# Scoring four heads at a time in float32, without stacks, with the mask of the transposed scores added by TensorE

## What was changed

The projections of q, k, v and of the attention's output are single float32 products instead of three float32r ones, with no split of x, context or those weights. The stacks are gone: a head's 16 rows are scored where the projection leaves them, in 32-row groups that each hold two heads; two copies of k exist, each with the other head's rows zeroed (`keys`, by a scale of 0 or 1 per partition), so that a product over 32 rows is one head's score. Four heads are scored by four products in four row groups. Each head has a bank of its own in S and in ST; two banks are emptied by one instruction pair. The negated maxima are written to columns 0, 32, 64 and 96 of a 128-column tile, transposed, copied to SBUF by ScalarE and added to ST by four products with one row (`ones_row`) instead of by a DMA. The causal mask of ST is added by TensorE. The projections of batch 1 stand among the steps of batch 0's attention, the loads of wk, wq, wv, ab and wb are issued by ScalarE's queue, and the router uses VectorE's `max` and `max_index`. The feed-forward products are the same.

```diff
@@ module level @@
-    ("k", 0), ("xT", 0), ("half", 0, "q"), ("q", 0), ("lo", 0, "q"), ("k", 1), ("half", 0, "v"), ("v", 0),
...
+def attention_steps():
+    fill_in = {
+        ("S", 0): [("v", 0, 1), ("k", 1)],
+        ("S", 1): [("xT", 1)],
+        ("S", 2): [("q", 1)],
+        ("S", 3): [("v", 1, 0), ("v", 1, 1)],
+        ("AV", 3): [("oT", 0, 0), ("oT", 0, 1)],
+        ("ST", 5): [("nT", 0)],
+        ("S", 7): [("wo", 0)],
+        ("ST", 7): [("x2T", 0), ("lga", 0)],
+    }
+    out = []
+    def put(step):
+        out.append(step)
+        out.extend(fill_in.get(step, ()))
+    put(("S", 0))
+    for n in range(NG):
+        if n + 1 < NG:
+            put(("S", n + 1))
+        put(("mT", n))
+        if n > 0:
+            put(("AV", n - 1))
+        put(("ST", n))
+    put(("AV", NG - 1))
+    return out
 STEPS = [
+    ("k", 0), ("xT", 0), ("v", 0, 0), ("q", 0), *attention_steps(),
+    ("base", 0, 0), ("oT", 1, 0), ("oT", 1, 1), ("base", 0, 1), ("nT", 1), ("base", 0, 2), ("wo", 1), ("base", 0, 3),
+    ("aT", 0), ("up1", 0, 0), ("up1", 0, 1), ("up2", 0, 0), ("up1", 0, 2), ("up2", 0, 1), ("down", 0, 0),
+    ("x2T", 1), ("lga", 1), ("up1", 0, 3), ("up2", 0, 2), ("down", 0, 1), ("up2", 0, 3), ("base", 1, 0), ("down", 0, 2),
...
@@ SyncE @@
-            for kind, part in (("k", 0), ("k", 1), ("q", 0), ("q", 1)):
-                stack(sp, stacked[0], kind, 0, 0, part)
-            stack_max(0, 0)
...
+            sp.dma_start(xin[:, 0:T, :], x_rows[0]).then_inc(x_loaded[0], 16)
+            sp.dma_start(cin[:, :, 0:SEQ], c_cols[0]).then_inc(c_loaded[0], 16)
...
@@ TensorE: projections, one float32 product where three float32r products stood @@
+            def project(dst, lhs, rhs, first):
+                for i in range(DK):
+                    last = mm(dst, lhs(i), rhs(i), start=first and i == 0, stop=True, skip_group_check=True)
+                return last
-                products(ps[:, half * SEQ:(half + 1) * SEQ], *operands[half], DK, half == 0, with_hi)
-                        last = products(ps[:, i * SEQ:(i + 1) * SEQ], *operands[i], DK, False, with_lo)
...
@@ TensorE: scores, transposed scores @@
-                            rows = slice(64 * m, 64 * m + SROWS)
-                            mm(ps_of(both[m])[:, n * width:(n + 1) * width], q_stack[b][rows, 4 * i + j, q0:q0 + P],
-                               k_stack[b][rows, 4 * i + j, 0:width], start=(n == 0), stop=False, skip_group_check=True)
...
+            def scores(n):
+                b, g = divmod(n, GROUPS)
+                m, a = divmod(g, PER_SLOT)
+                q, k = q_sb[b], k_sb[b][a]
+                if g == 0:
+                    wait_taken(pe, ("q", b))
+                if g == 0:
+                    pe.wait_ge(k_copied[b], 1)
+                if g == 1:
+                    wait_taken(pe, ("k", b))
+                for t in (1, 0):
+                    for j in range(SLOTS):
+                        fill = ("S", n, j // 2)
+                        if t == 1 and j % 2 == 0:
+                            wait_free(pe, fill)
+                        rows = slice(SLOT * j, SLOT * (j + 1))
+                        dst = score_banks(fill)[:, j % 2, P:EDGE] if t == 1 else score_banks(fill)[:, j % 2, 0:P]
+                        mm(dst, q[rows, m, t * P:(t + 1) * P], k[rows, m, 0:(t + 1) * P], start=(t == 1), stop=False,
+                           skip_group_check=True)
+                for j in range(SLOTS):
+                    fill = ("S", n, j // 2)
+                    edge = score_banks(fill)[:, j % 2, :].rearrange("p (n w) -> p n w", w=P)[:, 0:3:2, :]
+                    last = mm(edge, ident_b[:], causal[:].to_broadcast([P, T, P]), start=False, stop=True, skip_group_check=True)
+                    if j % 2 == 1:
+                        last.then_inc(full_sem(fill), 1)
+            def transposed_scores(n):
+                b, g = divmod(n, GROUPS)
+                m, a = divmod(g, PER_SLOT)
+                q, k, row = q_sb[b], k_sb[b][a], max_row[n % ROW_SLOTS]
+                for kt in range(T):
+                    for j in range(SLOTS):
+                        fill = ("ST", n, j // 2)
+                        if kt == 0 and j % 2 == 0:
+                            wait_free(pe, fill)
+                        rows = slice(SLOT * j, SLOT * (j + 1))
+                        dst = score_banks(fill)[:, j % 2, 0:SEQ] if kt == 0 else score_banks(fill)[:, j % 2, SEQ:EDGE]
+                        mm(dst, k[rows, m, kt * P:(kt + 1) * P], q[rows, m, kt * P:SEQ], start=(kt == 0), stop=False,
+                           skip_group_check=True)
+                for j in range(SLOTS):
+                    edge = score_banks(("ST", n, j // 2))[:, j % 2, :].rearrange("p (n w) -> p n w", w=P)[:, 0:3:2, :]
+                    mm(edge, ident_b[:], causal_T[:].to_broadcast([P, T, P]), start=False, stop=False, skip_group_check=True)
+                wait_taken(pe, ("mT", n))
+                for kt in range(T):
+                    for j in range(SLOTS):
+                        fill = ("ST", n, j // 2)
+                        r = SLOT * j
+                        dst = score_banks(fill)[:, j % 2, 0:SEQ] if kt == 0 else score_banks(fill)[:, j % 2, SEQ:EDGE]
+                        last = mm(dst, ones_row[r:r + 1, :], row[r:r + 1, kt * P:SEQ], start=False, stop=True, skip_group_check=True)
+                        if kt == T - 1 and j % 2 == 1:
+                            last.then_inc(full_sem(fill), 1)
...
@@ ScalarE @@
+            def keys(b, a):
+                fill = ("k", b)
+                if a == 0:
+                    wait_full(act, fill)
+                    act.wait_ge(own_half_set, 1)
+                ins = nc.scalar.activation(k_sb[b][a][:], halves(ps_of(fill)), ACT.Copy, scale=own_half[:, a:a + 1])
+                ins.then_inc(taken_sem(fill) if a == PER_SLOT - 1 else k_copied[b], 1)
...
+            def exps(n):
+                if n >= PROB_SLOTS:
+                    wait_full(act, ("AV", n - PROB_SLOTS))
+                for half in range(2):
+                    fill = ("ST", n, half)
+                    wait_full(act, fill)
+                    nc.scalar.activation(probs[:, n % PROB_SLOTS, 2 * half:2 * half + 2, :], score_banks(fill)[:, :, 0:EDGE], ACT.Exp,
+                                         scale=SCALE).then_inc(taken_sem(fill), 1)
...
@@ VectorE @@
+            def group_max(n):
+                if n >= 2:
+                    wait_full(dve, ("mT", n - 2))
+                for half in range(2):
+                    fill = ("S", n, half)
+                    wait_full(dve, fill)
+                    ps = score_banks(fill)
+                    at = slice(2 * half * SLOT, 2 * (half + 1) * SLOT, SLOT)
+                    v.tensor_reduce(maxima[n % 2][:, 0, at], ps[:, :, 0:P], AX.X, ALU.max, negate=True)
+                    v.tensor_reduce(maxima[n % 2][:, 1, at], ps[:, :, P:EDGE], AX.X, ALU.max, negate=True).then_inc(taken_sem(fill), 1)
...
@@ GpSimd @@
-                        p_.affine_select(out=blk, in_=blk, pattern=[[0, n], [1, P]], compare_op=ALU.is_ge, fill=0.0,
-                                         base=0, channel_multiplier=-1).then_inc(masked, 1)
+            p_.affine_select(out=causal_T[:, 0, :], in_=causal_T[:, 0, :], pattern=[[1, P]], compare_op=ALU.is_ge, fill=MASKED,
+                             base=0, channel_multiplier=-1).then_inc(pool_step, 1)
```

More of the change, by code:

```diff
@@ L100, in bank_of @@
[L100 to L113, removed]
@@ L116, in order_of @@
[L116 to L125, removed]
-    if kind == "base":
[L127 to L150, removed]
+WARM_UP = 10
@@ new lines, with fills_of, place_fills @@
+DOWN_BANKS = ((4,), (3, 6))
+def fills_of(step):
+    kind = step[0]
+    if kind in ("S", "ST"):
+        return [(kind, step[1], half) for half in range(2)]
+    if kind == "v":
+        return [("v", step[1])]
+    if kind == "base":
+        return [("up1", step[1], step[2])]
+    if kind == "down":
+        return [("result", step[1], k) for k in range(len(DOWN_BANKS[step[1]]))]
+    return [step]
+def place_fills():
+    where, number, before = {}, {}, {}
+    count, held = [0] * 8, [None] * 8
+    pair, side = 1, 0
+    for step in STEPS:
+        for fill in fills_of(step):
+            if fill in where:
+                continue
+            kind = fill[0]
+            if kind in ("S", "ST"):
+                banks = (2 * pair, 2 * pair + 1)
+                pair = (pair + 1) % 3
+            elif fill in SINGLE:
+                banks = (SINGLE[fill],)
+            elif kind in ("up1", "up2"):
+                banks = (UP_BANKS[fill[1]][fill[2]],)
+            elif kind == "result":
+                banks = (DOWN_BANKS[fill[1]][fill[2]],)
+            else:
+                banks = (6 + side,)
+                side = 1 - side
+            where[fill] = banks
+            count[banks[0]] += 1
+            number[fill] = count[banks[0]]
```

(179 more changed lines are left out.)

937 lines of the change are left out of this document (319 added, 618 removed), and 12 rows, old and new, of the table STEPS.

## What the kernel has to compute

```python
xq = (q @ wq.T).reshape(bsz, seqlen, 16, 16).transpose(0, 2, 1, 3)      # q = layernorm(x), k = v = ctx
...
scores = jnp.einsum('bhqd,bhkd->bhqk', xq, xk) / math.sqrt(HEAD_DIM)
scores = jnp.where(causal[None, None], scores, -jnp.inf)
attn = jax.nn.softmax(scores.astype(jnp.float32), axis=-1)
out = jnp.einsum('bhqk,bhkd->bhqd', attn, xv)
...
x = x + jnp.tanh(g_xattn[0]) * (out @ wo.T)
...
inter = h @ wi.T + bi + (h @ lora_A[e].T) @ lora_B[e].T                  # h = layernorm(x), e: the two best of 8
out = out + gate[..., None] * (jax.nn.relu(inter) @ wo.T + bo)
...
x = x + jnp.tanh(g_ffn[0]) * out                                         # x is 16 x 256 x 256, FF is 1024
```

## Baseline

| | |
|---|---|
| median of 3 runs | 130.12 us (129.4 to 130.28) |
| the profiled execution: its span on the slowest core | 129.7 us (cores 119.9 to 129.7) |
| TensorE busy, share of the span | 107.6 us, 83% |
| VectorE | 72.2 us, 56% |
| ScalarE | 46.8 us, 36% |
| GpSimd | 44.1 us, 34% |
| chain that ended last | PE 62%, DMA 15%, DVE 12%, ACT 4%, SPq 3%, issue 2% |

### One profiled run, no edit

One profiled execution on the slowest core, in us unless ns is written; L12 is line 12 of the kernel. 1 busy time (PEld: TensorE's weight loads), 2 busy tenths in 40 slices (PEclk: granted clock), 3 DMA queues, 4 the chain that ended last, 5 costly groups with the idle time before them and its releaser, 6 DMA issues.

```text
span 129.7 us, 2093 instructions; the slowest of 8 cores (119.9 to 129.7 us)
## 1 busy us (share of the span) xinstructions
PE 107.6 (83%) x767; PEld 84.9 (65%) x767; DVE 72.2 (56%) x193; ACT 46.8 (36%) x93; POOL 44.1 (34%) x57
## 2 busy tenths in 40 slices
PE   6657936939770999978789779999999999999991
PEld 2156925833340665545458436998999999999981
DVE  1659995208653365070043832386689899965362
ACT  3136611333000083456648433011356320256500
POOL 7143991008500046626232089100005613005500
PEclk9967997685555555595965875579999999999999
DMA  3994899999999004610000000000000000002002
GB/s 82 201 281 143 142 129 136 239 222 111 131 136 207 6 1 144 190 33 12 3 0 8 0 0 0 0 5 0 0 0 0 5 0 0 3 5 81 0 0 81
DMA packets 8298, 8.87 MB, mean 68 GB/s; under 512 B 1344, under 2 KB 7712, under 8 KB 8288
## 3 DMA queue, kind: packets, MB, share of 16 engines
q1 hardware_dynamic: 8000, 7.95, 30.2%
q0 software_dynamic: 288, 0.79, 4.4%
HBM read 5.00 MB, written 0.52 MB: 43 GB/s over the span
## 4 chain that ended last, share of the span: by engine, by line
PE 62%; DMA 15%; DVE 12%; ACT 4%; SPq 3%; issue 2%; POOL 0%; DVEq 0%
PE bank L425 28%; DMA q_stack<-a_lo 11%; PE bank L445 9%; PE bank L568 8%; PE bank L550 5%; DMA cin<-in_ctxT 4%; DVE xn L779 4%; PE bank L524 3%; PE bank L528 3%; SPq L348 2%; PE bank L579 2%; DVE neg_max L889 2%; PE bank L499 1%; ACT early L693 1%; DVE h_lo L785 1%
## 5 line engine op out<-in xcount | busy, mean ns | idle before, releaser
L889 DVE TENSOR_REDUCE neg_max<-bank 128x2 f32<-128x512 f32 (+1 forms) x24 | 15.4, 686 | 17.5 <-PE bank L528 17.5
L982 POOL TENSOR_SCALAR_AFFINE_SELECT early<-early 128x256 f32<-128x256 f32 (+1 forms) x24 | 11.3, 482 | 29.1 <-ACT early L693 28.5
L987 POOL TENSOR_TENSOR h_lo<-late,h_hi 128x512 fp32r<-128x512 f32 x7 | 9.5, 1353 | 32.6 <-DVE h_hi L934 32.6
L717 ACT ACTIVATE late<-bank,bi_sb 128x256 f32<-128x256 f32 x32 | 12.9, 473 | 17.3 <-PE bank L425 16.5
L693 ACT ACTIVATE early<-bank 128x512 f32<-128x512 f32 x24 | 13.0, 594 | 14.3 <-PE bank L550 14.3
L524 PE MATMUL bank<-k_stack,q_stack 48*128 48x128 f32 (+1 forms) x64 | 10.2, 438 | 7.1 <-DMA q_stack<-a_lo 3.1
L524 PEld LDWEIGHTS bank<-k_stack,q_stack 48*128 48x128 f32 x64 | 7.7, 304 | 11.4 <-issue 10.3
L568 PE MATMUL bank<-early,v_ones 128*32 128x128 f32 (+1 forms) x128 | 10.9, 509 | 0.8 <-POOL early L982 0.8
L550 PE MATMUL bank<-q_stack,k_stack 49*128 49x256 f32 (+1 forms) x64 | 8.6, 376 | 1.7 <-ACT early L693 1.7
L550 PEld LDWEIGHTS bank<-q_stack,k_stack 49*128 49x128 f32 x64 | 6.0, 241 | 6.1 <-issue 6.1
L425 PE MATMUL bank<-a_hi,wb_hi 128*128 128x256 f32 x32 | 9.2, 286 | 0.3 <-DVE a_lo L924 0.3
(11 more groups left out here) (150 smaller groups left out, 249.4 us busy)
## 6 DMA issues: line engine op xcount, KB each, us to landing
late<-in_wiT SPq DMA_DIRECT2D x2, 512.0 KB, 11.9
late<-in_w2T SPq DMA_DIRECT2D x1, 1024.0 KB, 5.7
xin<-in_x SPq DMA_DIRECT2D x2, 256.0 KB, 5.0
cin<-in_ctxT SPq DMA_DIRECT2D x2, 256.0 KB, 6.1
k_stack<-a_hi SPq DMA_DIRECT2D x4, 128.0 KB, 13.6
q_stack<-a_hi SPq DMA_DIRECT2D x4, 128.0 KB, 13.0
late<-in_bT SPq DMA_DIRECT2D x1, 512.0 KB, 14.4
out<-late SPq DMA_DIRECT2D x4, 128.0 KB, 1.8
```

The lines of the kernel that those rows point to most:

```text
L717: last = nc.scalar.activation(dst[:, i, :], ps[:, i * SEQ:(i + 1) * SEQ], ACT.Relu, bias=bi_sb[:, c:c + 1])
L889: v.tensor_reduce(neg_max[:, b, i, m, h0:h0 + n, min(part, 1)], ps_of(fill)[:].rearrange("p (n w) -> p n w", w=width), AX.X, ALU.max, nega ...
L982: p_.affine_select(out=blk, in_=blk, pattern=[[0, n], [1, P]], compare_op=ALU.is_ge, fill=0.0, base=0, channel_multiplier=-1).then_inc(mas ...
L987: p_.tensor_tensor(h_lo[:, slots_of(n), :], hidden[:, n % HSLOTS], h_hi[:, slots_of(n), :], ALU.subtract).then_inc(h_ready, 1)
```

## Timing with the edit

Slower: a run takes 5.2% more time than it did.

The changed kernel takes 137.18 us (median of 5 runs, 136.15 to 137.37) against 130.28 us before (5 runs): 1.052 times the time, 95% interval 1.044 to 1.060. It is slower by 6.9 us where 121 us were forecast. The profiled execution has a span of 135.3 us on its slowest core, core 2. In some executions the cores of one die show a lower granted clock than the others and the time is longer; ratios use the other executions alone, and where all five were such (the mask alone back on GpSimd), there is no ratio and the stages are read on the undisturbed die.

A forecast was written before the change was run, and what follows sets the result against it. TensorE was taken to bound the kernel from about 42 us on. Terms: 17 + 40 + 12 + 5 + 5 = 79 us, plus 43.5 and 1, gives 123.5; a better clock made it 121 us, range 111 to 134.

The forecast's parts named there:

- The first scores start at 17 us instead of 28: Kernel start: layer norm 0 ends at 10.9 us, about 6 us of work follows, so batch 0's scores start 11 us earlier.
- A group of four heads costs about 5 us, 8 groups 40: Attention: S, ST, AV at 1.4 us, two masks, maxima: 7.1 us at the lower clock, about 5 at 0.7.
- 18 float32 products at 0.48 us: Between attention groups: 256-column products, each four times a float32r one's 0.12 us; 8.6 us, 12 at clock 0.7.
- Attention ends at 79 us: End of attention: 17 + 40 + 12 + 5 + 5 us, where feed-forward products started at 86.25 us before.
- 5 us of stalls: Attention: TensorE waits on maxima, banks and layer norm 2, put at 5 us.
- The last 43.5 us stay, plus 1: Feed-forward part: unchanged from 86.25 to 129.7 us, plus 1 us for more of batch 1's projection and routing.
- Denser work lifts the clock beyond 0.7: TensorE's clock: denser work lifts it somewhat, so 121 us was taken instead of 123.5.
- row groups of 32 that do not overlap: Attention: S and ST cost 3 us instead of 1.4, adding about 18 us, kernel 139 us; chance of slower overall 0.20.
- The mask moved to TensorE: Attention: two masks a group on TensorE, each 1.0 us at the lower clock.

## Review

### Why the prediction was wrong

Forecast were 121 us (111 to 134), faster; measured were 137.2 us, slower by 6.9 us than the 130.3 us of before. The main cause: from 61 us on TensorE stands idle in stretches of 0.8 to 2.5 us, waiting for chains of other engines that nothing covers, and its clock falls to half (granted clock 0.50 to 0.52) from 66 to 80 us and from 97.5 to 107.5 us. With 30 products of zeros put into four of these gaps and no useful instruction placed differently, the clock stayed at 1.00 there and the kernel took 129.6 us, 7.6 us less; beside the kernel before it was then 0.7% slower, where the changed kernel was 5.2% slower. The gaps themselves are the second part: with a better order as well it took 125.1 us, 3.0% less than the kernel before.

Point by point:

- "The first scores start at 17 us instead of 28": right, 16.45 us. Without stacks and splits nothing but loads, one layer norm, transposes and float32 projections stands before them.
- "A group of four heads costs about 5 us, 8 groups 40": right in sum, 5.2 us a group, by two errors that cancel. The clock was 1.00 from 16.45 to 66.18 us, not 0.7. At full clock the 7.1 us forecast for the lower one would be 3.6; measured were 5.23. Most of the difference is S, forecast at 0.7 us and measured at 1.98: it has to begin with two heads, since banks still hold scores that ScalarE turns into exponentials, waits 0.48 us for the others, and so overlaps in part only. ST took 0.88 us, AV 0.78, the two masks 0.98 as forecast, the maxima 0.61 for 0.45.
- "18 float32 products at 0.48 us": the price is right, four of them took 1.89 us, 0.47 each. The sum had them at 12 us for a clock of 0.7; they ran at full clock, at about 8.5.
- "Attention ends at 79 us": the first feed-forward product started at 77.6 us. The end is right, again by errors that cancel: the clock was better than forecast, while S, and TensorE's 7.4 us of idle time (61.15 - 53.71) where 5 us of stalls were put in, cost more.
- "The last 43.5 us stay, plus 1": this is the step that failed. The part took 57.7 us (135.3 - 77.6), 13.2 more than forecast and 14.2 more than before. The forecast looked at which products stood there, which are indeed nearly the same, and not at the new order around them. TensorE's idle time rose from 3.0 us (43.45 - 40.44) to 11.1, 8.1 us more. The half clock over 2.7 us at its start and over 8.5 busy us later cost half of these, 5.6 us. Together 13.7 us of the 14.2: the rise is idle time and clock, and hardly more work. In the kernel before, batch 1's transposes and router product stood ahead of the first down step, and TensorE had 6.1 us of ready products while VectorE did batch 1's residual and layer norm (4.3 us). In the changed kernel VectorE does the same (89.5 to 93.8 us) ahead of the sum that the first down step needs, but that step waits 2.45 us with batch 1's transposes behind it, which could run; likewise batch 0's router product waits 1.92 us while the last AV stands behind it. Moving those two TensorE steps alone gave 131.2 us, 6.0 us less. The end had lost its cover too: with its order of before alone, the part from the first down step on took 36.8 us for 38.9, and the kernel 135.7 us. With the clock held and both orders mended the feed-forward part took 48.6 us, still 5.1 more than before; 1.9 us of this are waiting before the first down step and 1.5 us before the first expert product.
- "Denser work lifts the clock beyond 0.7": right for the attention (0.91 as a mean, 0.59 before), and the prediction took the full clock of the tail as given, which it was not. This lift carried the change: busy time times clock puts TensorE's work in the attention at 29 us of full clock before and 49 us after.
- The way named as the strongest to be slower, row groups of 32 that do not overlap: did not happen. Eight float32 products in four row groups took 0.87 us; one after the other, at 0.47 us for 256 columns and half of that for 128, they would take about 2.8 us by estimate, 3.2 times as long. The Trainium skill, in "TensorE: Matmul & The Clock Gate", Part 3 (Measured speedup vs the span model), gives 3.07 times for four row tiles of 512 columns; this trace agrees, with an estimate of 3.2. The kernel was slower by a way that the prediction didn't name.
- The mask moved to TensorE: its products take 4.3 us at full clock (8 x 0.54), and it costs more. With the orders mended and the clock at 1.00, the attention took 56.7 us with the masks of the transposed scores on TensorE and 51.9 us with GpSimd cutting the exponentials instead; the kernel took 125.1 and 121.2 us. A group came round in 5.23 us with them and in 4.50 without: beside its own 0.54 us the mask starts 0.20 us later behind the four row groups than the one-row products that otherwise follow. In the kernel as it was changed, the same step back shortened the attention from 59.5 to 54.3 us at a mean clock of 0.96.

Not tried: products of zeros in the kernel before, so how the two compare with both clocks held isn't known; the first hidden sum ahead of batch 1's layer norm on VectorE; each gap by itself.

### What to carry to other kernels

When a change rewrites the order of the steps, the part whose work stays the same has to be checked too: for each step ask what the engine will wait for there, and what ready work stands behind it. A gap of one or two microseconds on TensorE can cost more than itself: look at the granted clock in the stretch behind it, and price both. To find out how much of a loss is clock, put products of zeros into the gaps; nothing useful is moved by it. When two kernels run at different clocks, compare busy time times granted clock before calling their work equal.

### What the runs showed of the hardware

- The clock fell to half although no single gap was long. In the 4.4 us before 66.18 us TensorE was busy for 3.0, with one gap of 0.88 us ahead and one of 1.38 at their end; then the clock was 0.52 for 14 us, in which TensorE was busy for 12.2. The Trainium skill, "TensorE: Matmul & The Clock Gate", Part 1 (What's actually happening), says that the throttled state is the default and activity releases it; the run with products of zeros, at 1.00 from 16 us on, agrees. The kernel before doesn't show such a release from 46 to 54 us, where TensorE was busy for 8.00 of 8.00 us at 0.50.
- Nor did it rise soon here: from 97.5 to 107.5 us TensorE was busy for 8.5 of 10 us at 0.50.
- Float32 products of 16 useful rows, four at a time in row groups of 32, took 0.22 us a head for a whole causal score of 256 by 256 (0.87 us for four heads), beside 0.14 us a head for the mask (0.54 us for four): the bf16 mask, whose four products go one after the other, takes three fifths of the time of the scores it masks. Behind four row groups it also starts 0.20 us later than a float32r product of one row does (0.88 us after the scores' start, 0.68 us for the one-row product); whether the rows or the type make the difference is open.
- The same eight products took 0.87 us when all four row groups could start together, and 1.98 us, 0.48 of them idle, when two heads had to wait for banks.
